# Two causal probability tiles through one packed transpose, with a reordered last pair of heads, in a fused attention and FFN kernel

## Chip, cores, metric

One Trainium2 chip, 8 cores. The metric is device time in microseconds (us) of the slowest core. Each core computes 256 query rows (every fourth row of one of the two sequences of 1024), and no core talks to another.

## What is computed

```python
x = x + _layernorm(_L0_attn_ref(_layernorm(x), W_Q, W_K, W_V, W_O))   # 16 heads of 128, causal, x: (2, 1024, 512)
x = x + _layernorm(_L0_ffn_ref(_layernorm(x), w1, w3, w2))

# attention
scores = jnp.einsum('bhse,bhme->bhsm', q, k) * scale
scores = jnp.where(causal, jnp.float32(-1000000000.0), scores)
pattern = jax.nn.softmax(scores, axis=-1)
z = jnp.einsum('bhsm,bhme->bhse', pattern, v)
out = jnp.einsum('bhse,hde->bsd', z, W_O)

# FFN: the three weights are cut to -s, 0, s, where s is the mean of |w|
g = jax.nn.silu(h1) * h3
return jnp.einsum('bsh,dh->bsd', g, w2q)
```

## The kernel before

Every fp32 product is made of three products of rounded halves (`TERMS`): an operand is kept as a high half, which ScalarE (ACT) rounds off from PSUM, and a low half, which VectorE (DVE) subtracts. So each result of TensorE (PE) passes through ACT and then DVE before PE may use it.

The order of work is written out by hand, once for each engine: `steps` for PE, `vector_steps` for DVE and `scalar_steps` for ACT (which GpSimd, POOL, follows too). Per head h the steps are:

- **S**: the scores. The 256 queries are two tiles of 128. Tile 0 sees the first 512 keys (PSUM bank `score[0]`), tile 1 sees all 1024 (`score[1]` the first half, `score[2]` the second). 9 matmuls (L1047). DVE finds each row's maximum, adding the mask in the causal halves (L844, L852), and ACT takes the exponentials, one per half (L655).
- **T**: the probabilities are transposed, 128 x 128 at a time, 4 per half and 12 per head (L1058), into `tp[0]`, `tp[1]` and `score[0]`. Halves 0 and 1 go to `pt_low`, the third to `pt_high` (L661, L858).
- **K, Q, V**: projections of the next head or pair (L997, L1009, L1027), run ahead so that they cover the wait for the softmax.
- **Z**: probabilities times values for the first 512 keys (L1081, L1082). **Y**: for the second 512 keys the probabilities weigh the tokens themselves (L1102, L1104), once per pair of heads, and **W** takes those sums through W_V (L1115, L1116) and adds them to Z. **O**: the output projection (L1134), which DVE scales by the softmax's sum and adds to `acc` (L903). **M**: in head 7 the means for the ternary cut (L1200), read by DVE at L886 and L888.
- **X**: the normalised row tile 0 is transposed for the FFN, which follows the last head.

Each core's queries are spread evenly, so a tile's 128 queries fall on four 128-key tiles as four blocks of 32 (`OWN`): a block g of a tile sees only key tiles 0 to g of its causal half. `Z`, `Y` already skip the blocks that are masked; the transposes and the exponentials of before do not.

Heads are numbered from 0; an even head and the odd one behind it are a pair. Some idle time of DVE inside the heads holds other work (`ROOM`): sums of |w| in heads 1 to 6, and the ternary cut of w1 and w3 in heads 8 to 13 (`CUT_COUNT`). SyncE issues all DMAs, in one order, written in the `block.sync` part.

Two lines that set what the change moves:

```python
ahead = [*s, ("K", h + 1, 0), *t, ("Q", h + 1, 0), ("K", h + 1, 1)]
pe.wait_ge(s_exp, 3 * h + part + 1)          # transpose_probs: half `part` is exponentiated
```

## Time and profile before

| | us |
|---|---|
| median of 3 runs | 370.99 (370.55 to 371.32) |
| the profiled execution, its own time | 371.19 |
| its span, slowest core (core 2) | 369.4 |
| spans of the eight cores | 366.4 to 369.4 |
| PE busy | 352.8 (96%) |
| DVE busy | 261.8 (71%) |
| ACT busy | 161.9 (44%) |
| POOL busy | 93.8 (25%) |

The span runs from the first to the last instruction of a core, and the execution's own time is 1.8 us longer. "PEclk" in a row is the clock that TensorE was granted, as a share of 2.4 GHz. The profile records the start of a matmul early and its end modelled, so where two groups follow each other the cost of the first is the distance between the two starts.

### The profile page before, as it was taken

To read this page: it belongs to the slowest core of one execution; us is meant where nothing else is said; L and a number is where in the kernel's file an instruction comes from. 1 tells how busy PE (TensorE), PEld (TensorE's weight loads), DVE (VectorE), ACT (ScalarE), POOL (GpSimd) and SP (SyncE) were. 2 spreads that over 40 slices of the span, in tenths; PEclk is the share of its full clock that TensorE was granted. 3 is DMA by queue.
4 is the path that set the end of the run, shared out by engine and by line. 5 is a ranking of instruction groups with operands and counts; after the bars stand their busy time and mean duration, and the time that the engine had idled before them with its cause. 6 is when DMAs were issued, how large, how long until landed. Compare 5 with 4: busy or idle time off the path is not lost.

```text
span 369.4 us, 5530 instructions; the slowest of 8 cores (366.4 to 369.4 us)
## 1 busy us (share of the span) xinstructions
PE 352.8 (96%) x2142; PEld 315.3 (85%) x2142; DVE 261.8 (71%) x543; ACT 161.9 (44%) x332; POOL 93.8 (25%) x83
## 2 busy tenths in 40 slices
PE   5799999999999999999999999999999998889994
PEld 5788989898989898988889998999889986678883
DVE  4863495879774857755679668967887575858875
ACT  1474662446235623653364426353636254322420
POOL 3343840242124122412240423041214011101001
PEclk9999999999999999999999999999999999989999
DMA  7993364120284021112021202120022007300001
GB/s 191 336 303 108 89 222 177 57 87 5 83 266 181 10 85 58 44 43 86 5 83 59 85 0 87 57 87 0 10 78 87 0 3 206 134 2 1 2 0 57
DMA packets 8650, 32.08 MB, mean 87 GB/s; under 512 B 944, under 2 KB 944, under 8 KB 7984
## 3 DMA queue, kind: packets, MB, share of 16 engines
q1 hardware_dynamic: 8624, 31.72, 26.9%
q8 instruction: 17, 0.28, 0.3%
q14 instruction: 9, 0.07, 0.1%
HBM read 31.20 MB, written 0.52 MB: 86 GB/s over the span
## 4 chain that ended last, share of the span: by engine, by line
PE 89%; DVE 5%; DMA 2%; ACT 2%; issue 1%; POOL 0%; SPq 0%; POOLq 0%; DVEq 0%
PE accum L1027 13%; PE accum L997 12%; PE score L997 11%; PE score L1047 8%; PE accum L1009 6%; PE tp L1102 6%; PE score L1217 4%; PE tp L1058 4%; PE accum L1134 3%; PE tp L1134 3%; PE tp L1104 3%; PE accum L1115 2%; PE accum L1243 2%; PE accum L1081 2%; PE score L1081 2%; PE score L1058 2%
## 5 line engine op out<-in xcount | busy, mean ns | idle before, releaser
L655 ACT ACTIVATE probs<-score,small 128x512 f32<-128x512 f32 x48 | 32.8, 686 | 50.6 <-DVE small L844 35.1
L517 POOL TENSOR_TENSOR w_kqo<-raw_kqo,w_kqo 128x512 fp32r<-128x512 f32 x16 | 20.8, 1298 | 129.2 <-ACT w_kqo L594 129.2
L1027 PE MATMUL accum<-w_v,tokens 128*128 128x256 f32 x384 | 52.3, 291 | 0.0
L1027 PEld LDWEIGHTS accum<-w_v,tokens 128*128 128x128 f32 x384 | 48.9, 197 | 0.0
L997 PE MATMUL score<-tokens,w_kqo 128*128 128x512 f32 x192 | 46.4, 390 | 0.0
L997 PE MATMUL accum<-tokens,w_kqo 128*128 128x512 f32 x192 | 46.4, 390 | 0.0
L997 PEld LDWEIGHTS accum<-tokens,w_kqo 128*128 128x128 f32 x192 | 36.0, 188 | 7.5
L997 PEld LDWEIGHTS score<-tokens,w_kqo 128*128 128x128 f32 x192 | 34.9, 188 | 6.5
L1047 PE MATMUL score<-keys,qt 128*128 128x512 f32 x144 | 36.0, 392 | 0.1
L507 POOL TENSOR_TENSOR w_kqo<-raw_kqo,w_kqo 128x1024 fp32r<-128x1024 f32 x14 | 33.6, 2400 | 8.8 <-ACT w_kqo L590 8.8
L527 POOL TENSOR_TENSOR w_v<-raw_v,w_v 128x1024 fp32r<-128x1024 f32 x7 | 16.8, 2405 | 65.8 <-ACT w_v L601 65.8
L1102 PE MATMUL tp<-by_rows 128*128 128x512 f32 (+1 forms) x116 | 32.2, 342 | 1.4 <-DVE by_rows L858 1.0
L858 DVE TENSOR_TENSOR pt_low<-tp,pt_low 128x512 fp32r<-128x512 f32 x32 | 22.1, 692 | 12.6 <-ACT pt_low L661 10.3
L1047 PEld LDWEIGHTS score<-keys,qt 128*128 128x128 f32 x144 | 26.4, 188 | 5.5 <-DVE keys L751 0.5
L1009 PE MATMUL accum<-tokens,w_kqo 128*128 128x256 f32 x192 | 26.7, 288 | 0.1
L1104 PE MATMUL tp<-by_rows 128*128 128x256 f32 (+1 forms) x116 | 26.8, 250 | 0.0
L751 DVE TENSOR_TENSOR keys<-score,keys 128x512 fp32r<-128x512 f32 x16 | 11.1, 692 | 22.1 <-ACT keys L606 22.1
L1102 PEld LDWEIGHTS tp<-by_rows 128*128 128x128 f32 x116 | 21.8, 188 | 3.2 <-DVE by_rows L858 1.2
L670 ACT ACTIVATE y_rows<-tp 128x256 fp32r<-128x256 f32 x29 | 11.2, 385 | 29.9 <-PE tp L1104 29.9
L1009 PEld LDWEIGHTS accum<-tokens,w_kqo 128*128 128x128 f32 x192 | 23.8, 188 | 0.5 <-issue 0.5
L606 ACT ACTIVATE values<-accum 128x512 fp32r<-128x512 f32 x16 | 9.5, 602 | 30.0 <-PE accum L1027 30.0
L1104 PEld LDWEIGHTS tp<-by_rows 128*128 128x128 f32 x116 | 22.1, 190 | 0.2
(144 smaller groups left out, 716.1 us busy)
## 6 DMA issues: line engine op xcount, KB each, us to landing
ternary_f<-w SPq DMA_DIRECT2D x3, 2816.0 KB, 11.9
raw_kqo<-wkqo SPq DMA_DIRECT2D x14, 512.0 KB, 3.6
raw_kqo<-wkqo SPq DMA_DIRECT2D x18, 256.0 KB, 2.7
raw_v<-wv SPq DMA_DIRECT2D x7, 512.0 KB, 3.3
ternary_f<-x SPq DMA_DIRECT2D x8, 256.0 KB, 6.2
tokens_f<-w SPq DMA_DIRECT2D x1, 1536.0 KB, 8.7
tokens_f<-w SPq DMA_DIRECT2D x1, 1280.0 KB, 11.5
raw_v<-wv SPq DMA_DIRECT2D x2, 256.0 KB, 6.1
```

The lines of the kernel that those rows point to most:

```text
L507: nc.gpsimd.tensor_tensor(w_kqo[:, n % 2, 1, 0:2 * D], raw_kq(n), f32(w_kqo[:, n % 2, 0, 0:2 * D]), ALU.subtract).then_inc(s_kq, 1)
L517: nc.gpsimd.tensor_tensor(w_kqo[:, n % 2, 1, 2 * D:3 * D], raw_kqo[:, 2 * D:3 * D], f32(w_kqo[:, n % 2, 0, 2 * D:3 * D]), ALU.subtract).th ...
L655: nc.scalar.activation(probs[:, half_of(n)], score[n][:, :], ACT.Exp, bias=negmax[:, t:t + 1], scale=-1.0 if half == t else 1.0, accum_out ...
L858: nc.vector.tensor_tensor(lo, t_bank(op[2]), f32(hi), ALU.subtract).then_inc(s_t_free, 1)
L997: ins = nc.tensor.matmul(bank(op)[:, :], w_kqo[:, head % 2, a, c * E:(c + 1) * E], xnt[:, b, c, half_of(half)], start=(c == 0 and n == 0), ...
L1009: ins = nc.tensor.matmul(dst, w_kqo[:, head % 2, a, D + c * E:D + (c + 1) * E], own[:, b, c, :, 0:OWN], start=(c == 0 and n == 0), stop=(c ...
L1027: ins = nc.tensor.matmul(bank(op)[:, k * 2 * E:(k + 1) * 2 * E], xnt[:, a, c, q_tile(2 * part + k)], w_v[:, pair % 2, b, c * 2 * E:(c + 1) ...
L1047: ins = nc.tensor.matmul(score[tile + half][:, :], qt[:, a, q_tile(tile)], kt[:, b, half_of(half)], start=(n == 0), stop=(n == 2))
L1058: ins = nc.tensor.transpose(tbank[part][:, j * P:(j + 1) * P], probs[:, part * HALF + j * P:part * HALF + (j + 1) * P], identity[:, :])
L1102: nc.tensor.matmul(sums[:, :, first:P], x_rows[:, 0, j, q_tile(c)], p[:, :, first:P], start=(j == 0), stop=False)
L1104: ins = nc.tensor.matmul(sums[:, 0:2, first:P], x_rows[:, 1, j, q_tile(c)], p[:, 0:2, first:P], start=False, stop=(j == HK - 1))
L1134: ins = nc.tensor.matmul(bank(op)[:, :], zt[:, h % 2, a, q_tile(t)], w_kqo[:, (h + 1) % 2, b, 2 * D:3 * D], start=(n == 0), stop=(n == 2))
```

## The change

**Packing.** Each tile's causal half is a staircase: block g of 32 rows needs key tiles 0 to g. The change loads the first four token tiles in reverse order, so that tile 0's staircase is turned round (its mask `mask_low` is built from 4 small DMAs and 4 memsets, and key tile j of that half is needed by the blocks whose rows lie the other way), and writes both staircases into one `probs` of 5 key tiles. The exponentials of tile 0 go there first, as one 128 x 512 instruction into columns 128 to 640. Those of tile 1's causal half then overwrite the corner that tile 0 does not need, as four instructions of 32 rows with 128, 256, 384 and 512 columns. The first half of tile 1 goes into its own 512 columns. So a head has 9 transposes where it had 12: 4 of tile 1's first half, now first, and 5 of the packed tile, of which the last is its own step (T, 2). All land in one tensor `pt`, where Y and Z read them; the counts and widths of their matmuls stay.

**Order.** In a head, Q(h+1) stands between the first four transposes and the other five. M stands behind the first two Y steps and uses `score[0]`. Head 13's two O steps move from the end of head 13 into head 15. In head 14 the second K goes between the transposes and Q behind them. In head 15 Z, O and Y are in another order, the four transposes no longer alternate with them, and W of both heads of the last pair is made chunk by chunk, each behind the Y chunk that it needs. The ternary cuts are shared out otherwise (`CUT_COUNT`, `ROOM`). ACT's copy of the last output weights moves from the end of head 14 to behind head 15's transposes.

**DMAs.** w3 is loaded in two pieces around another load; the residual and the output move in 5 DMAs each, 4 of 32 rows and one of 128, since tile 0's rows are turned round. The load of w2 for the cut waits for Q(15) instead of the second K(15).

```diff
-    ahead = [*s, ("K", h + 1, 0), *t, ("Q", h + 1, 0), ("K", h + 1, 1)]
+    ahead = [*s, ("K", h + 1, 0), t[0], ("Q", h + 1, 0), t[1], t[2], ("K", h + 1, 1)]
     if h == HEADS - 2:
-        return ahead
+        return [*s, ("K", h + 1, 0), t[0], ("K", h + 1, 1), t[1], t[2], ("Q", h + 1, 0)]
...
-        return [("Z", h - 1, 0), s[0], ("Z", h - 1, 1), s[1], t[0], ("O", h - 1, 0), ("Z", h, 0), t[1], ("O", h, 0), t[2],
-                ("Z", h, 1), *[("Y", h // 2, c) for c in range(C)], ("W", h - 1, 1), ("W", h, 1), ("O", h - 1, 1),
-                ("X", h, 0), ("O", h, 1)]
+        return [("O", h - 2, 0), s[0], s[1], ("O", h - 2, 1), ("Z", h - 1, 0), ("Z", h - 1, 1), t[0], t[1], t[2],
+                ("Z", h, 1), ("Z", h, 0), ("O", h - 1, 0), ("Y", h // 2, 0), ("O", h, 0),
+                *[("Y", h // 2, c) for c in range(1, C)], ("W", h - 1, 1), ("W", h, 1), ("O", h - 1, 1), ("X", h, 0),
+                ("O", h, 1)]
...
-    return ahead + mean + [y[0], y[1], ("Z", h, 0), y[2], y[3], ("half V", pair + 1, 1), ("W", h - 1, 0), ("V", pair + 1, 1),
+    return ahead + [y[0], y[1], *mean, ("Z", h, 0), y[2], y[3], ("half V", pair + 1, 1), ("W", h - 1, 0), ("V", pair + 1, 1),
...
-ROOM = ({("S", 2): (4, 2), ("K", 1): (4, 3)},
-        {("S", 2): (4, 2), ("Q", 0): (2, 0), ("Y", 3): (2, 1)})
+ROOM = ({("S", 2): (4, 2), ("K", 1): (4, 2)},
+        {("S", 2): (4, 2), ("T", 2): (2, 0), ("Y", 3): (2, 1), ("W", 0): (0, 1)})
...
+                        if t == 0:
+                            nc.scalar.activation(probs[:, P:LOW], score[0][:, :], ACT.Exp, bias=negmax[:, 0:1], scale=-1.0,
+                                                 accum_out=rowsum[:, 0:1]).then_inc(s_exp, 1)
+                        else:
+                            nc.scalar.activation(probs[:, LOW:LOW + HALF], score[1][:, :], ACT.Exp, bias=negmax[:, 1:2],
+                                                 scale=1.0, accum_out=rowsum[:, 1:2]).then_inc(s_exp, 1)
+                            act.wait_ge(s_exp, EXPS * h + 1)
+                            for g in range(HK):
+
+                                rows = slice(g * OWN, (g + 1) * OWN)
+                                nc.scalar.activation(probs[rows, 0:(g + 1) * P], score[2][rows, 0:(g + 1) * P], ACT.Exp,
+                                                     bias=negmax[rows, 1:2], scale=-1.0, accum_out=rowsum[rows, 2:3]
+                                                     ).then_inc(s_exp, 1)
...
-                pe.wait_ge(s_exp, 3 * h + part + 1)
-                for j in range(HK):
...
+                pe.wait_ge(s_exp, EXPS * h + (2 if part == 0 else EXPS))
+                first = (LOW, 0, HALF)[part]
+                for j in range(1 if part == 2 else HK):
...
-                pe.wait_ge(s_t_free, 3 * h + (1 if h >= HEADS - 2 and t == 0 else 2))
+                pe.wait_ge(s_t_free, 3 * h + (1 if h >= HEADS - 2 and t == 1 else 3))
...
+            def project_last():
+
+                for c in range(C):
+                    pe.wait_ge(s_y_free, C * (PAIRS - 1) + c + 1)
+                    for lane in range(2):
+                        z = z_bank(("W", LAST - 1 + lane, 1))[:, :, 0:P]
```

How the order of instructions moves, at three places. `score0` is a buffer of `score`, and so on. First PE in an even head, from the scores to the last projection. Before:

```order
L1047 MATMUL score2<-keys,qt 128x512 x2
L997 MATMUL accum1<-tokens,w_kqo 128x512 [waits s_acc_free,s_kq]
L997 MATMUL accum1<-tokens,w_kqo 128x512 x11
L1058 MATMUL tp0<-identity,probs 128x128 [waits s_exp,s_acc_free]
L1058 MATMUL tp0<-identity,probs 128x128 x3
L1058 MATMUL tp1<-identity,probs 128x128 [waits s_exp,s_acc_free]
L1058 MATMUL tp1<-identity,probs 128x128 x3
L1058 MATMUL score0<-identity,probs 128x128 [waits s_exp]
L1058 MATMUL score0<-identity,probs 128x128 x3
L1009 MATMUL accum0<-tokens,w_kqo 128x256 [waits s_acc_free]
L1009 MATMUL accum0<-tokens,w_kqo 128x256 x11
L997 MATMUL score2<-tokens,w_kqo 128x512 x12
```

PE in the same place, after:

```order
L1096 MATMUL score2<-keys,qt 128x512 x2
L1044 MATMUL accum1<-tokens,w_kqo 128x512 [waits s_acc_free,s_kq]
L1044 MATMUL accum1<-tokens,w_kqo 128x512 x11
L1110 MATMUL tp0<-identity,probs 128x128 [waits s_exp,s_acc_free]
L1110 MATMUL tp0<-identity,probs 128x128 x3
L1056 MATMUL accum0<-tokens,w_kqo 128x256 [waits s_acc_free]
L1056 MATMUL accum0<-tokens,w_kqo 128x256 x11
L1110 MATMUL tp1<-identity,probs 128x128 [waits s_exp,s_acc_free]
L1110 MATMUL tp1<-identity,probs 128x128 x3
L1110 MATMUL score0<-identity,probs 128x128 [waits s_exp]
L1044 MATMUL score2<-tokens,w_kqo 128x512 x12
```

Three transposes into `score0` are gone, and Q's 12 matmuls stand ahead of the five of the packed tile, which wait for all the exponentials.

Second, ACT in an even head, from the exponentials to the copy of K. Before:

```order
L655 ACTIVATE probs,small<-score0,small 128x512 [waits s_negmax]
L655 ACTIVATE probs,small<-score1,small 128x512 [waits s_negmax]
L655 ACTIVATE probs,small<-score2,small 128x512
L661 ACTIVATE pt_low<-tp0 128x4x128 [waits s_t]
L606 ACTIVATE keys<-accum0 128x512 [waits s_acc]
```

ACT in the same place, after:

```order
L687 ACTIVATE probs,small<-score0,small 128x512 [waits s_negmax]
L690 ACTIVATE probs,small<-score1,small 128x512 [waits s_negmax]
L696 ACTIVATE probs,small<-score2,small 32x128 [waits s_exp]
L696 ACTIVATE probs,small<-score2,small 32x256
L696 ACTIVATE probs,small<-score2,small 32x384
L696 ACTIVATE probs,small<-score2,small 32x512
L702 ACTIVATE by_rows<-tp0 128x4x128 [waits s_t]
```

One instruction has become four, and the copies of the transposed tiles and of K stand behind all of them.

Third, PE in head 15 around the transposes, after (before, each of the three transposes stood between Z and O steps of the two heads):

```order
L1110 MATMUL tp0<-identity,probs 128x128 [waits s_exp]
L1110 MATMUL tp0<-identity,probs 128x128 x3
L1110 MATMUL tp1<-identity,probs 128x128 [waits s_exp,s_acc_free]
L1110 MATMUL tp1<-identity,probs 128x128 x3
L1110 MATMUL score0<-identity,probs 128x128 [waits s_exp]
L1133 MATMUL accum0<-by_rows,values 128x2x128 [waits s_acc_free,s_t_free]
```

Nothing stands between the first four transposes and the packed tile's five, and Z(15, 1) follows them at once.

## Rows read from the trace of the kernel before

**Rows 1.** The page's busy time of each engine over the span

```profile
PE 352.8 (96%) x2142; PEld 315.3 (85%) x2142; DVE 261.8 (71%) x543; ACT 161.9 (44%) x332; POOL 93.8 (25%) x83
```

**Rows 2.** Waits of PE: who for whom, us in total, times, longest

```profile
PE accum L1115 <- DVE y_rows L808: 1.4, 1, 1.4
PE tp L1102 <- DVE by_rows L858: 1.0, 1, 1.0
PE accum L1081 <- issue: 0.8, 1, 0.8
PE score L1217 <- DVE tokens L776: 0.7, 1, 0.7
PE tp L1058 <- ACT probs L655: 0.7, 1, 0.7
PE tp L1102 <- DVE small L888: 0.4, 1, 0.4
```

**Rows 3.** Windows, core 2, of pairs 2 and 3: length, busy by engine, PEclk, DMA, GB/s

```profile
106.23:144.00 37.77, 37.77 (x239) 34.17 (x239) 24.11 (x52) 17.71 (x37) 9.80 (x6) 1.00 0.31 106
144.00:182.57 38.57, 38.18 (x241) 34.47 (x241) 25.00 (x58) 17.71 (x37) 9.80 (x6) 1.00 0.18 55
```

**Rows 4.** Timeline of PE in head 4: start, us, instructions

```profile
106.06 2.20 PE L1047 MATMUL score<-keys,qt 128*128 128x512 f32 x9
108.11 2.89 PE L997 MATMUL accum<-tokens,w_kqo 128*128 128x512 f32 x12
110.83 1.04 PE L1058 MATMUL tp<-identity,probs 128*128 128x128 f32 x8
111.71 0.60 PE L1058 MATMUL score<-identity,probs 128*128 128x128 f32 x4
112.06 1.67 PE L1009 MATMUL accum<-tokens,w_kqo 128*128 128x256 f32 x12
113.57 2.89 PE L997 MATMUL score<-tokens,w_kqo 128*128 128x512 f32 x12
...
120.38 2.23 PE L1047 MATMUL score<-keys,qt 128*128 128x512 f32 x9
```

**Rows 5.** Timeline of ACT, the exponentials of head 4 and one of head 5

```profile
109.90 0.69 ACT L655 ACTIVATE probs<-score,small 128x512 f32<-128x512 f32 x1 [1.38 <-DVE small L852]
110.49 0.19 ACT L655 ACTIVATION_READ_ACCUMULATOR probs<-score,small 128x1 f32 x1
110.58 0.68 ACT L655 ACTIVATE probs<-score,small 128x512 f32<-128x512 f32 x1
111.15 0.20 ACT L655 ACTIVATION_READ_ACCUMULATOR probs<-score,small 128x1 f32 x1
...
124.11 0.69 ACT L655 ACTIVATE probs<-score,small 128x512 f32<-128x512 f32 x1 [0.73 <-DVE small L852]
```

**Rows 6.** Groups of ACT by form: two widths of one function, and the copy

```profile
L661 ACT ACTIVATE pt_low<-tp 128x512 fp32r<-128x512 f32 x32 | 19.2, 599 | 3.8 <-PE tp L1058 3.0
...
L690 ACT ACTIVATE keys_f<-score,small 128x512 f32<-128x512 f32 x4 | 2.8, 690 | 11.1 <-PE score L1217 5.7 <-PE accum L1217 5.4
...
L690 ACT ACTIVATE keys_f<-score,small 128x384 f32<-128x384 f32 x2 | 1.2, 582 | 4.1 <-PE accum L1217 2.1 <-PE score L1217 2.0
```

**Rows 7.** Groups of DVE by form: the low half of a transposed tile

```profile
L858 DVE TENSOR_TENSOR pt_low<-tp,pt_low 128x512 fp32r<-128x512 f32 x32 | 22.1, 692 | 12.6 <-ACT pt_low L661 10.3
```

**Rows 8.** Timeline of PE, the last pair: output, values and scores

```profile
294.37 1.53 PE L1134 MATMUL accum<-w_kqo,zt 128*128 128x512 f32 x6
...
307.56 0.28 PE L1081 MATMUL accum<-pt_low,values 128*128 128x256 f32 x1
...
308.43 1.60 PE L1047 MATMUL score<-keys,qt 128*128 128x512 f32 x6
```

**Rows 9.** Windows of PE alone, 324 to 327 us, core 0 and core 2

```profile
324.00:327.00 3.00, 3.00 (x24) 1.00 0.00 0
...
324.00:327.00 3.00, 3.00 (x16) 0.56 0.00 0
```

More of the change, by code:

```diff
@@ L48 @@
 LAST = HEADS - 1
+PACKED = HK + 1
+LOW = PACKED * P
+EXPS = 2 + HK
 EARLY = (("V", 0, 0), ("V", 0, 1), ("K", 0, 0), ("Q", 0, 0), ("K", 0, 1))
@@ L307, in bank @@
             if kind == "K":
-                return score[2] if part else accum[2]
+                return accum[2] if part == 0 else score[1] if n == LAST else score[2]
             if kind == "M":
-                return tp[1]
+                return score[0][:, 0:3]
             if kind == "Y":
                 return (tp[1], score[1], score[2], score[0])[part] if n == PAIRS - 1 else tp[part % 2]
-            if n < HEADS - 2:
+            if n < HEADS - 2 and op not in (("O", LAST - 2, 0), ("O", LAST - 2, 1)):
                 if kind == "O":
@@ L317, in bank @@
             if kind == "O":
-                return {(LAST - 1, 0): bank(("Q", LAST, 0)), (LAST, 0): tp[0], (LAST - 1, 1): accum[2], (LAST, 1): tp[1]}[n, part]
-            return accum[2] if part == 0 else bank(("K", LAST, 0)) if n == LAST - 1 else bank(("Q", LAST, 0))
+                return tp[1] if part and n != LAST - 1 else accum[2]
+            if part == 0:
+                return bank(("Q", LAST, 0)) if n == LAST - 1 else tp[0]
+            return bank(("K", LAST, 0)) if n == LAST - 1 else bank(("Q", LAST, 0))
         def full(op):
@@ L808, in split_sums @@
                 nc.vector.tensor_tensor(lo, cross, place, ALU.add).then_inc(free, 1)
+            nc.vector.memset(mask_low[:, :], 0.0).then_inc(s_blank, 1)
+            dve.wait_ge(s_blank, 1)
+            for g in range(1, HK):
+                nc.vector.memset(mask_low[g * OWN:(g + 1) * OWN, 0:g * P], MASKED).then_inc(s_blank, 1)
             x_statistics(0, 2)
@@ L1043, in scores @@
                 for half in range(tile + 1):
-                    if half == 1:
+                    if tile and half == (h < LAST):
                         pe.wait_ge(s_acc_free, done(("K", h, 1)))
@@ L1055, in transpose_probs @@
                     pe.wait_ge(s_acc_free, done(("O", h - 2, part)))
-                pe.wait_ge(s_exp, 3 * h + part + 1)
-                for j in range(HK):
-                    ins = nc.tensor.transpose(tbank[part][:, j * P:(j + 1) * P],
-                                              probs[:, part * HALF + j * P:part * HALF + (j + 1) * P], identity[:, :])
+                elif h == LAST and part == 1:
+                    pe.wait_ge(s_acc_free, done(("O", h - 2, 1)))
+                pe.wait_ge(s_exp, EXPS * h + (2 if part == 0 else EXPS))
+                first = (LOW, 0, HALF)[part]
+                for j in range(1 if part == 2 else HK):
+                    ins = nc.tensor.transpose(tbank[part][:, j * P:(j + 1) * P], probs[:, first + j * P:first + (j + 1) * P],
+                                              identity[:, :])
                 ins.then_inc(s_t, 1)
@@ L1189, in _ @@
                         weigh_tokens(op)
-                    elif op[0] == "W":
+                    elif op == ("W", LAST, 1):
+                        project_last()
+                    elif op[0] == "W" and op[1] < LAST - 1:
                         project_weighed(op)
@@ L1198, in _ @@
                         pe.wait_ge(s_totals, 1)
-                        pe.wait_ge(s_t_free, 3 * h + 2)
-                        nc.tensor.matmul(bank(op)[:, 0:3], ones[:, :], totals, start=True, stop=True).then_inc(s_acc, 1)
+                        pe.wait_ge(s_t_free, 3 * h + 3)
+                        nc.tensor.matmul(bank(op), ones[:, :], totals, start=True, stop=True).then_inc(s_acc, 1)
             def up(i):
```

166 lines of the change are left out of this document (96 added, 70 removed).

## The prediction

> **What bounds the kernel now.** I read the page's busy times first: PE is busy 96% of the span and DVE, next, 71% [rows 1], so almost any time that PE does not need is a gain. Then the waits of PE [rows 2]: six single waits, 5.0 us in all, and not one of them recurs from head to head. Five of them, 4.6 us, are in the last pair of heads and where the FFN begins; the sixth, 0.4 us, is the one for the means in head 7. Then the windows of two pairs of heads [rows 3]: 37.77 us with PE busy for 37.77. So in the heads only what PE issues counts, and ACT (17.71 us of 37.77) and DVE have room, provided that no result comes too late. The pair with the means takes 38.57 us, 0.80 more. Last the timeline of one head [rows 4, 5], which shows how much room each result has.
>
> **Term 1, transposes removed.** Eight of them lie between the starts at 110.83 and 111.71, 0.11 us each [rows 4]. Three fewer per head are 0.33 us; in heads 0 to 13 that is 14 x 0.33 = **4.6 us**, all on PE's path. Heads 14 and 15 come under term 4. The matmuls of Z and Y keep their number and widths and read strided columns as they did; nothing for them.
>
> **Term 2, the new wait for the exponentials.** The five packed transposes may start when the last of the block exponentials is done. In head 4 the scores start at 106.06 and the exponential of tile 1's first half at 109.90, 3.84 later; the next follows 0.68 behind it, so instruction and accumulator read together cost about the instruction's own 0.69 [rows 5]. The blocks start at +4.52. No exponential of another width is in the trace, but another ACT function goes from 690 ns at 512 columns to 582 at 384, 108 ns for 128 columns [rows 6]. By that slope the four take 0.37, 0.47, 0.58 and 0.69. The last starts at +5.94 and its read ends 0.57 + 0.20 later [rows 5], at +6.7. PE: four transposes from 110.83 (+4.77), 0.44, then Q, 1.51 (112.06 to 113.57) [rows 4], so the five are due at +6.7. With some 0.05 for the semaphore PE waits about 0.05 in an even head. Odd heads reach the exponential at +3.73 (124.11 less 120.38) [rows 4, 5], so there is no wait. Seven even heads make **+0.35 us**. Bounds: the blocks can hardly take less than by this slope, which leaves 0; and if each block's exponential and read stood one behind the other, 2.1 for the four would be 2.9 (2.1 plus 4 x 0.20), 0.7 more in every head. I take the slope, since the pair of rows nearest to it, two 512-wide exponentials back to back, shows the read hidden; the other end is a rival below.
>
> The Trainium skill ("ScalarE: Activation LUTs", What ACT_TABLE_LOAD costs) puts an ACTIVATE with a per-partition bias at about 280 ns plus 0.833 ns per column, whatever the function, with neighbours overlapping by 93 ns. By that each of the four, and the first half before them, is 20 ns longer than above (706 against the row's 686 at 512), the wait 0.1 us longer in an even head, and the sum about 0.9 us higher. The row for 512 decides for me.
>
> What waits behind these exponentials on ACT: the copy of the first four transposes, then K, the output weights, the packed tile, Q and the single last tile. They start at +6.6 where they started at about +5.4 before. At 0.50 per 512-wide copy (0.60 each, less an overlap of 0.1) [rows 6] the last tile's copy ends near +9.1. DVE's part follows each by 0.7 [rows 7] and is done near +9.95, while Z or Y is due after the second K, 7.3 + 2.73 = +10.0. So that wait is also near zero, with a margin of 0.05, which is thin. K and Q are not read before the next head, at +14.3 (120.38 less 106.06). POOL's split of the weights for head h+2 starts about a microsecond later and has some 5 us in hand. DVE's sums and cuts stand where DVE is idle; the cut moved behind the first W of head 9 fits to within 0.1. Nothing for these.
>
> **Term 3, the means.** M now comes after two Y steps and in a bank that they do not use, so PE need not wait for DVE to read it: of the 0.80 us more that its pair takes [rows 3], M itself and its weight loads keep about 0.25. **-0.55 us**, of which 0.4 is the wait in the rows [rows 2].
>
> **Term 4, the last pair.** Six more transposes go: -0.66. The waits were 4.6 us: 0.7 for an exponential, 0.8, 1.0 for a DVE split, 1.4 for the Y sums, 0.7 at the FFN's first matmul [rows 2]. Moving head 13's two O steps takes work from a full place and puts it where PE waited: six matmuls, 294.37 to about 295.8 [rows 8]; it adds nothing. What waits come after:
> - S(15, 0) behind Q's split: 0.4 of ACT and 0.4 of DVE after Q's end, less one O step of 0.7 that stands before it: 0.25.
> - The packed transposes of head 15 behind the exponentials. These are ready 6.1 to 6.6 after the scores start, as in an odd head; before them PE has the scores 2.05 [rows 4], O 0.7, two Z steps 1.7 (one is 307.56 to 308.43 [rows 8]) and four transposes 0.44, together 4.9. 1.2, of which part is pipeline drain: 1.1.
> - Z(15, 1) behind the split of the first four, whose copy stands on ACT behind all exponentials: copy 0.6 and split 0.7 [rows 6, 7] against 0.55 of transposes: 0.65.
> - The last W chunk behind Y's last split. DVE has the output row, its statistics and the residual between the Y splits and is late by 1.3, as before (1.4); three of the four chunks now run first, but the weights wait for the same split.
> - O(14, 1) 0.1 and the FFN's first matmul 0.6, the same chain as before.
>
> Together 4.0 against 4.6: -0.6, and with the transposes **-1.3 us**. Bounds for the waits: 3.0 (the chunked W hides another microsecond) and 5.5 (every wait a half longer), so term 4 lies between -2.3 and +0.2. The middle is from the chain itself.
>
> ACT's copy for the last output weights no longer stands ahead of K(15)'s copy waiting for its DMA. The DMAs: mask and w3 are wanted at head 0 and 1 and are issued many microseconds earlier; four 32-row stores go out with tile 0, while tile 1 is computed; the last store is one DMA, as now. DVE's memsets stand where it waits for the first token tile. Nothing for all of these. The FFN is unchanged.
>
> **Sum.** -4.6 + 0.35 - 0.55 - 1.3 = **-6.1 us**. The profiled execution took 371.19, 0.2 above the median of 370.99; the sum gives 365.1 for it and **364.9** for the median. A measurement of this kernel can tell about 0.2% (0.74 us) from no change.
>
> **A second unknown: TensorE's clock in the last pair.** Core 2 was granted 0.56 of the full clock on average between 324 and 327 us, so mostly the 1.2 GHz level, just behind the 1.4 us wait for the Y sums; core 0 had 1.00, so 2.4 GHz, in the same window of the same program [rows 9]. It costs core 2 about 3.0 x 0.44 = 1.3 us, and the time is that of the slowest core. My sum leaves it as it is.
>
> **Rivals.**
> 1. *The clock.* For: the waits move. If no core falls to 1.2 GHz in the last pair, another 1.3 us goes: 363.6. If it falls earlier, behind the two waits of head 15 that now stand close together, and stays for longer, 1.3 to 1.5 come on top: 366.3. Against both: the wait for the last Y split stays in length and place. 0.15 for the first, 0.08 for the second.
> 2. *ACT's chain is longer by 0.1 to 0.2 per head*, through the narrow exponentials or the copies behind them. For: both margins above are within 0.05 us, and the interpolation is from another function. Against: the 512-wide rows. 0.15 x 15 heads = 2.3 us: 367.1. 0.17. (The rule quoted above would land in this case, at 365.8.)
> 3. *The blocks are slow: slower than before.* If the four exponentials run one after another with their reads, or if each costs as much as a 512-wide one whatever its columns (4 x 0.69 = 2.8), the packed transposes start 0.7 us late in all 16 heads: +11 us, 376. It decides where the four together take 2.1 + 6.1/16 = 2.5 us. For: every block has a small instruction of its own behind it and uses 32 lanes of 128. Against: the read is hidden in the rows. 0.04.
> 4. *The change does not deliver*: PE works the same time, since transposes are hidden behind the load of weights of their neighbours or the Z and Y matmuls pay for the new layout. Against: 0.11 us per transpose is a distance between starts. 371, 0.04.
>
> **Chances.** Forecast 0.52, clock 0.23, longer chain 0.17, slow blocks 0.04, no gain 0.04. Faster 0.92, the same 0.04, slower 0.04. The range takes in the clock's two ends, term 4's bounds and the longer chain: 362.6 to 367.4.
>
> **What would show it.** PE busy in the heads' windows: a pair at 37.1 us with idle time under 0.15. The four exponentials' starts: 0.37, 0.47, 0.58 apart. Waits of PE for ACT's `probs`: at most 0.1 in even heads, one of about 1.1 in head 15; none for M. The FFN as long as before. I am wrong if a wait recurs in every head by more than 0.2, if a pair takes longer than 37.5, or if the last pair, from the scores of head 14 to the first FFN matmul, is not about 1.3 us shorter once the moved O steps are set off.

## The result: slower by 1.8%

The changed kernel took 377.81 us (median, 377.4 to 391.44) against 371.13 for the kernel before (370.55 to 371.46): ratio 1.0179 [1.0162, 1.0196]. 364.9 had been forecast, so the chance of 0.92 stood on the wrong side, and the time lies 10 us above the range. The 391.44 is an execution in which two cores of one die ran at a lower clock (0.90); the ratio leaves such executions out, here and below.

The profiled execution took 377.4 and its slowest core, core 3, spans 375.6. Its stretches, read from the starts of the scores in TensorE's timeline, beside the forecast's terms laid on core 2 of before (-4.8 in the heads from terms 1 to 3; two O steps, 1.36, moved from head 13 to the tail; term 4 there):

| stretch, us | before, core 2 | forecast | after, core 3 |
|---|---|---|---|
| start to the first scores | 30.09 | 30.09 | 28.59 |
| heads 0 to 13 | 265.65 | 259.5 | 269.03 |
| scores of head 14 to the first FFN matmul | 34.39 | 34.45 | 38.35 |
| the rest, FFN | 39.27 | 39.27 | 39.63 |
| span | 369.4 | 363.3 | 375.6 |

Of the 12.3 that are missing, 9.5 lie in the heads and 3.9 in the last pair; the FFN is 0.4 longer, and the start to the first scores, 1.5 shorter on this core, takes off the rest.

The windows of pairs 2 and 3 on core 3, which answer to [rows 3]:

```profile
105.72:144.28 38.56, 38.04 (x233) 33.30 (x232) 23.02 (x53) 20.61 (x49) 9.77 (x6) 1.00 0.30 91
144.28:183.18 38.90, 38.31 (x235) 33.55 (x234) 24.16 (x59) 20.62 (x49) 9.80 (x6) 1.00 0.17 54
```

A pair takes 38.56 where it took 37.77 and 37.1 was forecast. Six transposes are gone, the clock is 1.00, and TensorE is idle or stalled for longer than they took. ACT's busy time went from 17.71 to 20.61. The pair with the means is now only 0.34 above its neighbour, where it was 0.80 above.

TensorE's waits after, core 3, as in [rows 2]:

```profile
PE tp L1110 <- ACT probs L696: 4.3, 11, 1.5
...
PE accum L1165 <- DVE y_rows L849: 1.3, 1, 1.3
PE accum L1133 <- DVE by_rows L905: 0.4, 1, 0.4
```

A wait that recurs is new: 11 times for the block exponentials. It shows 0.35 in an even head, which is half of what the head lost. The rest is in the timeline of head 4 (compare [rows 4]):

```profile
105.72 2.20 PE L1096 MATMUL score<-keys,qt 128*128 128x512 f32 x9
107.75 2.88 PE L1044 MATMUL accum<-tokens,w_kqo 128*128 128x512 f32 x12
110.48 0.63 PE L1110 MATMUL tp<-identity,probs 128*128 128x128 f32 x4
110.86 1.68 PE L1056 MATMUL accum<-tokens,w_kqo 128*128 128x256 f32 x12
112.90 0.63 PE L1110 MATMUL tp<-identity,probs 128*128 128x128 f32 x4 [0.35 <-ACT probs L696]
113.36 0.27 PE L1110 MATMUL score<-identity,probs 128*128 128x128 f32 x1
113.39 3.01 PE L1044 MATMUL score<-tokens,w_kqo 128*128 128x512 f32 x12
116.37 0.47 PE L1133 MATMUL accum<-by_rows,values 128*128 128x512 f32 x1
...
120.51 2.23 PE L1096 MATMUL score<-keys,qt 128*128 128x512 f32 x9
```

The packed transposes start at +7.18, where the forecast had them due at +6.7. From the second K (113.39) to Z (116.37) it is 2.98 instead of the 2.73 of the working. Behind a single transpose this distance is 2.84 where nothing is late (111.57 to 114.41 in the run with one exponential below), so 0.14 of it is a wait for the copies and splits of the transposed tiles, which hides in the distance without being shown as a wait.

ACT in the same head (compare [rows 5]):

```profile
109.55 0.69 ACT L690 ACTIVATE probs<-score,small 128x512 f32<-128x512 f32 x1 [1.39 <-DVE small L899]
110.14 0.19 ACT L690 ACTIVATION_READ_ACCUMULATOR probs<-score,small 128x1 f32 x1
110.23 0.35 ACT L696 ACTIVATE probs<-score,small 32x128 f32<-32x128 f32 x1
110.49 0.19 ACT L696 ACTIVATION_READ_ACCUMULATOR probs<-score,small 32x1 f32 x1
110.70 0.47 ACT L696 ACTIVATE probs<-score,small 32x256 f32<-32x256 f32 x1
111.07 0.19 ACT L696 ACTIVATION_READ_ACCUMULATOR probs<-score,small 32x1 f32 x1
111.29 0.57 ACT L696 ACTIVATE probs<-score,small 32x384 f32<-32x384 f32 x1
...
111.98 0.68 ACT L696 ACTIVATE probs<-score,small 32x512 f32<-32x512 f32 x1
112.57 0.18 ACT L696 ACTIVATION_READ_ACCUMULATOR probs<-score,small 32x1 f32 x1
112.78 0.60 ACT L702 ACTIVATE by_rows<-tp 128x512 fp32r<-128x512 f32 x1
113.27 0.60 ACT L640 ACTIVATE keys<-accum 128x512 fp32r<-128x512 f32 x1
113.89 0.63 ACT L628 ACTIVATE w_kqo<-raw_kqo 128x512 fp32r<-128x512 f32 x1
```

Each instruction is as long as forecast (0.35, 0.47, 0.57, 0.68). The distances between their starts are not: 0.47, 0.59, 0.69, 0.80 instead of 0.37, 0.47, 0.58, 0.69. Behind the first half the next instruction comes 0.09 after the start of the row-sum read (110.14 to 110.23), behind a block 0.21. The four together take 2.55 instead of 2.1. Further down, the copy of the output weights follows K's by 0.62 where two copies are otherwise 0.48 to 0.50 apart.

### The profile page after: what moved, and what is told of

Read it like the earlier page. It is cut to its first block, busy times and chain, and to the rows that moved or that the text cites. A ratio compares the mean times of both kernels' runs of the same rounds, so it can differ in the third digit from the quotient of the medians.

```text
span 375.6 us, 5548 instructions; the slowest of 8 cores (371.5 to 375.6 us)
## 1 busy us (share of the span) xinstructions
PE 356.8 (95%) x2094; PEld 310.7 (83%) x2094; DVE 259.0 (69%) x547; ACT 185.5 (49%) x428; POOL 93.3 (25%) x83
## 4 chain that ended last, share of the span: by engine, by line
PE 66%; DVE 14%; ACT 14%; issue 3%; DMA 2%; SPq 0%; POOLq 0%; DVEq 0%; POOL 0%
PE accum L1074 13%; PE score L1044 12%; ACT probs L696 9%; PE tp L1153 6%; PE score L1288 4%; PE accum L1203 3%; ACT probs L690 3%; PE tp L1154 3%; PE tp L1110 3%; PE tp L1203 3%; DVE score L899 3%; PE accum L1133 2%; PE accum L1044 2%; DVE small L895 2%; PE score L1096 2%
## 5 line engine op out<-in xcount | busy, mean ns | idle before, releaser
L1044 PE MATMUL score<-tokens,w_kqo 128*128 128x512 f32 x192 | 47.9, 398 | 0.0
L905 DVE TENSOR_TENSOR by_rows<-tp,by_rows 128x512 fp32r<-128x512 f32 x32 | 22.1, 691 | 33.1 <-ACT by_rows L702 33.0
L696 ACT ACTIVATE probs<-score,small 32x128 f32<-32x128 f32 (+1 forms) x64 | 33.1, 518 | 1.2
L1153 PE MATMUL tp<-by_rows 128*128 128x512 f32 (+1 forms) x116 | 33.3, 352 | 0.0
L687 ACT ACTIVATE probs<-score,small 128x512 f32<-128x512 f32 x16 | 11.1, 692 | 34.4 <-DVE small L891 34.4
L1153 PEld LDWEIGHTS tp<-by_rows 128*128 128x128 f32 x116 | 22.4, 193 | 4.3 <-DVE by_rows L905 2.9
L1110 PE MATMUL tp<-identity,probs 128*128 128x128 f32 x128 | 20.3, 282 | 4.8 <-ACT probs L696 4.3
```

The source lines that it names most:

```text
L696: nc.scalar.activation(probs[rows, 0:(g + 1) * P], score[2][rows, 0:(g + 1) * P], ACT.Exp, bias=negmax[rows, 1:2], scale=-1.0, accum_out=r ...
L905: nc.vector.tensor_tensor(lo, t_bank(op[2]), f32(hi), ALU.subtract).then_inc(s_t_free, 1)
L1044: ins = nc.tensor.matmul(bank(op)[:, :], w_kqo[:, head % 2, a, c * E:(c + 1) * E], xnt[:, b, c, half_of(half)], start=(c == 0 and n == 0), ...
L1110: ins = nc.tensor.transpose(tbank[part][:, j * P:(j + 1) * P], probs[:, first + j * P:first + (j + 1) * P], identity[:, :])
L1153: nc.tensor.matmul(sums[:, :, first:P], x_rows[:, 0, j, q_tile(c)], p[:, :, q], start=(j == 0), stop=False)
```

## The experiments

Fifteen kernels were run. Theory A: ACT's chain (the exponentials and the copies behind them) is too late and nothing else is wrong. Theory B: the packed layout, the order or the clock is slow by itself. All edits are to the changed kernel unless said.

**One exponential for the four.** Tile 0's probabilities are wrong by it, since the packed corner is overwritten.

```diff
-                            for g in range(HK):
-
-                                rows = slice(g * OWN, (g + 1) * OWN)
-                                nc.scalar.activation(probs[rows, 0:(g + 1) * P], ...
+                            nc.scalar.activation(probs[:, 0:HALF], score[2][:, :], ACT.Exp, bias=negmax[:, 1:2], scale=-1.0,
+                                                 accum_out=rowsum[:, 2:3]).then_inc(s_exp, 1)
```

> The changed kernel, with tile 1's causal half exponentiated by one 128 x 512 instruction in the place of the four of 32 rows. It overwrites columns that tile 0 needs, so the probabilities of tile 0 are not the reference's; the amount of work of all other engines stays. Theory A (ACT's chain of exponentials and the copies behind it are late in every head): the packed transposes are free to start 5.3 us after the scores, before PE comes to them at 6.7, both waits of a head go, an even head falls from 14.78 to about 14.0 us and an odd one from 23.76 to about 23.15, and the time from 377.8 to 365 to 367 us. Theory B (PE itself has become slower, through the new layout that Z and Y read or through its clock): heads stay near 14.8 and 23.8 and the time above 375 us.

364.33, ratio 0.9811 [0.9781, 0.9841]. The pair on core 1:

```profile
104.46:141.60 37.14, 37.14 (x234) 33.40 (x232) 23.12 (x53) 17.30 (x37) 9.81 (x6) 1.00 0.34 106
```

And from its second K to Z in head 4:

```profile
111.57 3.00 PE L1040 MATMUL score<-tokens,w_kqo 128*128 128x512 f32 x12
114.41 0.39 PE L1129 MATMUL accum<-by_rows,values 128*128 128x512 f32 x1
```

37.14 with TensorE busy throughout: the forecast's 37.1. The stretches are 29.85, 259.18, 32.27 and 39.6. B falls; layout and order bring all that was forecast once ACT is in time.

**The blocks without row sums** (`accum_out` left out; the softmax's sum is wrong).

> The changed kernel, with the four 32-row exponentials left as they are but without their row sums, so no accumulator read follows them; tile 1's softmax sum is wrong. If the read and the gap of 0.21 us behind it are what makes the block exponentials longer than forecast (theory A1): distances of about 0.25, 0.37 and 0.47 us, the last done 6.3 us after the scores, no wait left, even head about 14.0, odd 23.15, 366 us. If 32-row instructions cost the extra 0.12 us whether or not a read follows (theory A2): distances of 0.37 to 0.6 and an even head of 14.1 to 14.3 us, 367 to 370 us.

371.65, ratio 1.0012 [0.9999, 1.0025]. The four take 2.14 us, almost exactly the forecast's 2.1, and even so the pair takes 37.79. Both readings put down for this run were too low (366, and 367 to 370): the even head took 14.4. So the reads cost 0.1 each, the excess between the blocks is still there, and the working behind the blocks had no margin: at 2.14 the heads were already 0.65 per pair too long.

**Four instructions of 128 rows by 128 columns** side by side (tile 0's probabilities are wrong).

> The changed kernel, with the four exponentials of 32 rows replaced by four of all 128 rows and 128 columns each, side by side, each with its row sum and read. It overwrites what tile 0 needs, so tile 0's probabilities are wrong, and tile 1's sum is incomplete. If the gap of 0.21 us behind a read comes from the 32 rows (A2), here it is 0.09, and the four start 0.35 us apart; if it comes from the sequence of exponential and read itself (A1), it is 0.21 and they start 0.47 apart.

364.19 (one execution), heads of 14.01 and 23.13. The instructions are 0.34 apart, with 0.09 behind each read, and K's copy and that of the weights are 0.48 apart. Four instructions with four reads cost nothing on TensorE's path; something in those of 32 rows does.

**ACT and DVE take the copies of the transposed tiles first.**

```diff
-    order = [*s, t[0], ("K", h + 1, 0), ("o", h + 1, 0), t[1], ("Q", h + 1, 0), t[2]]
+    order = [*s, *t, ("K", h + 1, 0), ("o", h + 1, 0), ("Q", h + 1, 0)]
```

> The changed kernel, with ACT and DVE taking the three transposed tiles of a head ahead of K, the output weights and Q (heads 0 to 13). Theory A: PE's wait for the exponentials stays (about 0.5 us in an even head, 0.2 in an odd one), and the wait of Z and Y for the last transposed tile, which the profile does not show as idle time but as a second K that takes 2.98 us for 2.73, goes: even head 14.5, odd 23.5, time 374 to 375 us. If the second K stays at 2.98 us, it is slow for a reason of its own.

375.18, ratio 1.0102 [1.0075, 1.0128]. Head 4's packed transposes still wait (0.33), but K to Z is 2.81 instead of 2.98, and the head takes 14.54 instead of 14.79. So the hidden wait at Z was the copies' and is real; with what follows it in the head it makes 0.25 of the 0.78 lost there, the smaller part.

**The blocks in the kernel before**, which keeps its 12 transposes and its order (the block part of the change alone; nothing is left out).

> The kernel before with only the exponentials by query blocks put in (four instructions of 32 rows for tile 0's causal half instead of one of 128, in its own columns; all its transposes stay). If the four instructions behind one another are what costs (theory A, with 0.12 us more behind each): the chain ends about 0.69 to 2.55 us, 1.9 later, where its third transposes have no such slack, so 1.0 to 1.9 us a head more, 386 to 398 us. If the slow part is the packed layout or the order of the changed kernel (theory B): within 1 us of the kernel before.

Ratio 1.0617 [1.0596, 1.0638], heads of 15.84 and 24.85 where before had 14.32 and 23.46. Its one large recurring wait, on core 1:

```profile
PE score L1069 <- ACT probs L665: 18.2, 15, 1.3
```

The third transposes start at +7.07 after the scores there, where they stood at +5.65. The late end of the blocks is the same whatever the layout. In the changed kernel it costs half of this (1.42 a pair over 37.14, against 2.91). The likely reason is its order, with Q between the transposes; no run has that order alone.

**The last pair's chunk-wise W alone, in the kernel before** (`project_last` and nothing else).

> The kernel before with the chunk-wise W of the last pair alone. The prediction had 0.6 us for the shorter waits there, and 0.66 for transposes that this run keeps: 0.3 to 0.9 us faster, ratio 0.9975 to 0.9992, if the last pair is bound by the waits for W; same within 0.2 us if the copies or the clock set the end there; slower if the smaller pieces let the granted clock fall again on more cores.

369.29, ratio 0.9957 [0.9941, 0.9974], so 1.6 us, more than expected. Core 2 between 320 and 328 us, before and with this edit:

```profile
320.00:328.00 8.00, 6.61 (x39) 6.27 (x39) 4.66 (x14) 1.71 (x5) 0.80 (x2) 0.79 0.00 0
```

```profile
320.00:328.00 8.00, 7.14 (x45) 5.75 (x44) 6.50 (x15) 3.16 (x6) 0.14 (x1) 1.00 0.01 2
```

The 1.4 us wait for the Y sums is gone, and so is the loss of clock: before, four cores (2, 3, 4, 6) had 0.79 in this window, now none. From the scores of head 14 to the FFN, core 0, whose clock was 1.00 in both, went from 32.81 to 31.95, and core 2 from 34.39 to 32.07. So in these two executions 0.9 came from the waits and another 1.5 from the clock on core 2, the slowest before. In the changed kernel, with its other order of Z, O and Y, the same W did not remove this wait: it is 1.3 to 1.5 us there.

**What in the 32-row blocks costs?** First the number of rows:

> The four instructions of the causal half all take the same 32 rows and 128 columns each, so neither the first partition nor the width changes from one to the next (the probabilities of tile 0 are wrong, and the four row sums are not used). Theory A2 (an instruction of 32 rows leaves more time behind it): the next one starts 0.21 us after the start of the row-sum read, 0.47 apart, as in the changed kernel. Rival: the extra 0.12 us came from the change of the first partition or of the width from one instruction to the next; then 0.09 behind the read and 0.34 to 0.35 apart, as with four instructions of 128 rows.

```profile
108.66 0.34 ACT L696 ACTIVATE probs<-score,small 32x128 f32<-32x128 f32 x1
108.92 0.18 ACT L696 ACTIVATION_READ_ACCUMULATOR probs<-score,small 32x1 f32 x1
109.01 0.34 ACT L696 ACTIVATE probs<-score,small 32x128 f32<-32x128 f32 x1
```

> As the run with the same 32 rows, but 64 rows. If the extra time belongs to every instruction that takes fewer than all 128 rows, 0.21 us behind the read, 0.47 apart; if it grows as the rows fall, between 0.09 and 0.21; if only the 32 rows have it, 0.09 and 0.34.

0.34 to 0.35 apart in both, 0.09 behind the read; 364.58 and 364.53 (one execution each, as in all runs of this series). A2, which I held after the run with four quarters, falls: few rows cost nothing. Then the moving row against the changing width:

```diff
                                 rows = slice(g * OWN, (g + 1) * OWN)
-                                nc.scalar.activation(probs[rows, 0:(g + 1) * P], score[2][rows, 0:(g + 1) * P], ACT.Exp,
-                                                     bias=negmax[rows, 1:2], scale=-1.0, accum_out=rowsum[rows, 2:3]
+                                nc.scalar.activation(probs[rows, q_tile(g)], score[2][rows, q_tile(g)], ACT.Exp,
+                                                     bias=negmax[rows, 1:2], scale=-1.0, accum_out=rowsum[rows, 2 + g:3 + g]
...
```

> Four instructions of 32 rows by 128 columns in columns of their own, as in the run with the same 32 rows (where the next one started 0.09 us behind the start of the read), but with the first row moving from 0 to 32, 64 and 96. Theory A3 (the extra 0.12 us is paid where the first row of an instruction differs from that of the one before): 0.21 us behind each of the four reads, the copy of the first transposes included, and the four take 1.8 to 1.9 us together. Rival A4 (it belongs to widths that change, or to outputs that begin at the same column): 0.09 us, 0.34 apart.

```profile
108.77 0.34 ACT L696 ACTIVATE probs<-score,small 32x128 f32<-32x128 f32 x1
109.02 0.19 ACT L696 ACTIVATION_READ_ACCUMULATOR probs<-score,small 32x1 f32 x1
109.23 0.36 ACT L696 ACTIVATE probs<-score,small 32x128 f32<-32x128 f32 x1
109.50 0.19 ACT L696 ACTIVATION_READ_ACCUMULATOR probs<-score,small 32x1 f32 x1
```

> Four instructions on the same 32 rows, of 32, 96, 128 and 256 columns side by side. Theory A3: 0.09 us behind each read as with equal widths. Rival A4, in its form that the changing width costs: 0.21 us behind the read where the next width differs from the last.

A3 holds: with the moving row 0.21 behind each read and 1.89 for the four; with changing widths on fixed rows 0.09 behind each. The whole excess is paid where the first row changes. The moving row alone took 367.21, fixed rows 364.0 to 364.6; two of its cores had a mean clock of 0.973 and 0.974, so not all of the difference is in the heads (0.14 a pair).

The 0.62 between K's copy and the weights' went the same way: 0.62 with the moving row, 0.47 to 0.48 with fixed rows, although neither copy moves. Two more runs looked for its cause.

> As the run with the moving first row, but the four instructions are copies with a constant scale instead of exponentials, so that they read nothing from SBUF (the probabilities of tile 0 are wrong). Theory A5: an instruction of ScalarE starts only when the one before has finished where its rows begin at another group of 32 than the last input from the same memory, or the last output, did. It says that the distance from the copy of K to the copy of the output weights, 0.62 us in the changed kernel and in the run with the moving row and 0.47 to 0.48 where the rows stay, is the same thing: the weights' copy is the first instruction to read SBUF after the last block, whose bias began at row 96. So here, without a bias, that distance is 0.47 to 0.50, while the four starts and the first copy of the transposes still come 0.10 to 0.12 us later than they would with fixed rows (by score and output). The rival, that the 0.62 comes from the chain being late or from the moving rows in some other way: it stays at 0.60 or more.

It took 367.85. The distance stayed 0.62, so A5 in this form, through the bias alone, falls. But the reads of the row sums now came late themselves:

```profile
107.69 0.25 ACT L696 ACTIVATE probs<-score 32x128 f32<-32x128 f32 x1
107.85 0.18 ACT L696 ACTIVATION_READ_ACCUMULATOR probs<-score 32x1 f32 x1
108.06 0.27 ACT L696 ACTIVATE probs<-score 32x128 f32<-32x128 f32 x1
108.34 0.20 ACT L696 ACTIVATION_READ_ACCUMULATOR probs<-score 32x1 f32 x1
```

The first read starts 0.16 behind its instruction, the second 0.28, after it has ended.

> As the run with the moving first row and no bias, but without the row sums, so that nothing in the four instructions touches SBUF as an input. In that run the later reads of the row sum had started 0.28 us behind their instruction instead of 0.16, and the copy of the output weights still came 0.62 behind the copy of K. Theory A6: the read of a row sum counts as an input from SBUF at its own first row, so it was held itself, and left ScalarE's last SBUF input at row 96. Then without bias and without reads nothing is left at row 96: the distance from the copy of K to that of the weights is 0.47 to 0.50, while the four starts and the first copy of the transposes still show a hold each, about 0.25 to 0.30 apart. Rival: 0.62 stays, and comes from the moving rows in some other way.

```profile
108.67 1.13 ACT L696 ACTIVATE probs<-score 32x128 f32<-32x128 f32 x4
109.83 0.60 ACT L702 ACTIVATE by_rows<-tp 128x512 fp32r<-128x512 f32 x1
110.32 0.59 ACT L640 ACTIVATE keys<-accum 128x512 fp32r<-128x512 f32 x1
110.80 0.63 ACT L628 ACTIVATE w_kqo<-raw_kqo 128x512 fp32r<-128x512 f32 x1
```

Four in 1.16, 0.29 apart, the weights' copy 0.48 behind K's, and 363.14 in all. That fits A6: with no bias and no read, nothing is left behind at row 96 in SBUF, and the 0.62 is gone. With the bias and without the reads (the blocks without row sums) it was 0.61 to 0.62. ACT's chain also ends earlier here (K's copy at +6.2 in an even head, +6.9 with the moving row), but the lateness of the chain is an unlikely cause: in the run below that adds on VectorE in the changed kernel's order, K's copy stands at +6.6 and the distance is 0.48.

**The packing without moving rows** (nothing is left out). ACT takes each causal half in one instruction of 128 rows, and DVE adds the overlapping 384 columns (the masked ones are exactly zero):

```diff
+                            nc.scalar.activation(probs[:, HALF:2 * HALF], score[2][:, :], ACT.Exp, bias=negmax[:, 1:2],
+                                                 scale=-1.0, accum_out=rowsum[:, 2:3]).then_inc(s_exp, 1)
...
+                        dve.wait_ge(s_exp, EXPS * h + 2)
+                        nc.vector.tensor_tensor(probs[:, 0:3 * P], probs[:, 0:3 * P], probs[:, HALF + P:2 * HALF], ALU.add
...
-    ahead = [*s, ("K", h + 1, 0), t[0], ("Q", h + 1, 0), t[1], t[2], ("K", h + 1, 1)]
+    ahead = [*s, ("K", h + 1, 0), ("Q", h + 1, 0), *t, ("K", h + 1, 1)]
```

The first of the two runs keeps the changed kernel's order, the second has the new one (last two lines).

> As the run with the addition on VectorE, but with the changed kernel's own order of transposes and projections on the three engines. The first transposes then wait for the third exponential instead of the second, about 0.69 us later. Theory A: this wait shows in the chain of each head unless the K projection covers it, 0.3 to 0.7 a head, so 368 to 374 us; theory B makes no difference between the two orders beyond that and has both at 371 or above.

373.0, ratio 1.0047 [1.0032, 1.0062]: the first transposes wait 0.51 for the third exponential, as expected.

> The packing kept, the 32-row instructions gone: ScalarE takes each causal half in one instruction of 128 rows by 512 columns into columns of its own, and VectorE adds the 384 columns of tile 1 that overlap onto tile 0's (the masked ones are exactly zero after the exponential, so that the sum is the packed tile); TensorE takes the next head's K and Q projections before the transposes, and the two other engines follow that order. Theory A (only the late end of ScalarE's chain stood against the gain): the pair of heads at 37.1 to 37.4 us as with one exponential in the place of the four, 364 to 366 us, faster than both kernels, ratio 0.982 to 0.987. Theory B (the packed layout itself is slow): the pair stays at 38 or above, 371 or more. A third way: the addition on VectorE (some 0.5 us, beside 14 us per head of which VectorE has about 70% busy) sits ahead of the copies out of PSUM and delays them, and then the wait moves to the splits of T: 37.6 to 38, 367 to 370.

371.14, ratio 0.9989 [0.9978, 1.0]. Heads 0 to 7 are at 13.99 and 23.13, the forecast's; heads 8 to 13 at 15.4 and 24.0. In heads 8 to 13 DVE has the ternary pieces, and they stand ahead of the splits of T. DVE in head 8, then POOL in the same stretch:

```profile
200.95 1.66 DVE L834 SCALAR_TENSOR_TENSOR ternary<-ternary_f,small,is_less 128x512 fp32r<-128x512 f32 x1
202.52 0.68 DVE L904 TENSOR_TENSOR by_rows<-tp,by_rows 128x512 fp32r<-128x512 f32 x1
...
203.98 1.81 DVE L910 TENSOR_TENSOR small<-small 128x1 f32<-128x1 f32 x1
```

```profile
200.50 1.56 POOL L552 TENSOR_TENSOR w_kqo<-raw_kqo,w_kqo 128x512 fp32r<-128x512 f32 x1 [10.15 <-ACT w_kqo L629]
203.37 2.40 POOL L542 TENSOR_TENSOR w_kqo<-raw_kqo,w_kqo 128x1024 fp32r<-128x1024 f32 x1 [1.32 <-ACT w_kqo L625]
```

The third form of the expectation came true, for these heads; how much of it is the pieces themselves and how much the stall beside GpSimd was not separated. One piece was then put ahead of the addition, where DVE waited 0.84 for ACT:

```diff
-ROOM = ({("S", 2): (4, 2), ("K", 1): (4, 2)},
+ROOM = ({("S", 2): (4, 1), ("K", 1): (4, 2)},
...
+                        for k in cuts[:1]:
+                            ternary(k)
+                        cuts = cuts[1:]
                         dve.wait_ge(s_exp, EXPS * h + 2)
```

> As the run with the addition on VectorE; only the cutting of the second W into ternary values is placed otherwise in heads 8 to 13: one piece goes ahead of the addition, where VectorE waits 0.84 us for ScalarE anyway, and one behind it, instead of two behind it. In that run the pairs of heads 0 to 7 took 37.12 us, as forecast, and those of heads 8 to 13 39.4, with the two pieces and a stall beside GpSimd's instruction ahead of the splits of T. If these pieces were the cause: pairs of 37.1 to 37.4 in heads 8 to 13, 5 to 7 us off the 371.1, so 364 to 366, faster than the kernel before, ratio 0.981 to 0.987. If it was something else that begins with head 8 (the clock, a transfer, ScalarE): pairs stay above 38.5 and the time above 369.

**364.09** (363.96 to 364.41), ratio 0.9805 [0.9791, 0.9819]: 7 us faster than the kernel before and 13.7 faster than the change, with every product still made. Pairs 1, 2, 4 and 5 are at 37.11 to 37.15 us on all cores.

## Why the prediction was wrong, step by step

- **What bounds the kernel**: right. TensorE's path and the readiness of single results decided every run.
- **Term 1**, -4.6: right. An even head went from 14.32 to 14.01 and an odd one from 23.46 to 23.13 where ACT was in time.
- **Term 2**, +0.35: the step that failed. The four blocks were priced by a slope over columns, with distances as between two 512-wide instructions. The durations held; the distances did not, since each of the four followers begins at another group of 32 rows. The four took 2.55 us instead of 2.1, and the weights' copy came 0.14 late. In head 4 (the changed kernel less the one with a single exponential) the packed transposes start 0.53 later, Z comes 0.14 more behind the second K, and 0.11 lies in small pieces around them, 0.78 in all. An odd head, put at nothing, lost 0.64. Over heads 0 to 13 that is 9.85 us where 0.35 was forecast. The bounds, 0 and +0.7 a head, held the even head only nearly; the value was taken at the wrong end.
- **The margins** in term 2 were the second failure, though the text called them thin. By time of the four blocks, a pair took 37.14 at 1.36 us (four quarters), 37.28 at 1.89 (moving rows), 37.79 at 2.14 (no row sums), 38.56 at 2.55. The path begins to follow somewhere between 1.36 and 1.89 us, and from 1.89 on it follows at nearly twice the rate, as it runs through both heads of a pair. The forecast's 2.1 already lay past the knee: at 2.14 it is 0.65 a pair or 4.5 us in the sum. That is an upper figure, since the run at 2.14 also has the 0.14 at the weights' copy, which the forecast did not know of.
- **The Trainium skill's rule** ("ScalarE: Activation LUTs", What ACT_TABLE_LOAD costs), +0.9 us in the sum, pointed the right way with a tenth of the size. The 128-wide exponentials of 128 rows took 369 ns against 387 by it, the 512-wide ones 690 against 706: the row decided rightly here.
- **Term 3**, -0.55: right. Head 7 is 0.26 longer than other odd heads (23.39 to 23.13), 0.78 before.
- **Term 4**, -1.3: right in sign where ACT was in time. With one exponential core 1 took 32.27 from head 14's scores to the FFN, against 32.8 plus the moved 1.36 on a core of before that kept its clock: -1.9, inside its bounds. In the changed kernel the waits of head 15 on core 0 were 1.47 for the exponentials (1.1 forecast), 0.77 at Z(15, 1) (0.65) and 1.44 for the Y sums (1.3), so most of the gain in waits was gone there.
- **The clock** (rival 1) did come on top. Core 3 after:

```profile
312.00:320.00 8.00, 6.14 (x38) 5.55 (x36) 3.00 (x10) 5.29 (x15) 1.27 (x1) 0.73 0.72 221
320.00:328.00 8.00, 8.00 (x36) 7.13 (x36) 4.57 (x10) 1.33 (x4) 0.79 (x2) 0.63 0.00 0
```

Core 5 after, 8 us later:

```profile
328.00:336.00 8.00, 7.01 (x25) 5.03 (x26) 5.98 (x13) 2.39 (x4) 1.58 (x4) 0.79 0.01 2
```

Cores 2 and 3 lost the clock between 312 and 328 us (0.63 to 0.81), behind the 1.47 us wait for the exponentials of head 15. The other six kept 1.00 there and fell later, behind the wait for the Y sums: 0.79 between 328 and 336 us, as core 3 a second time. Core 3's stretch from head 14 to the FFN is 38.35, that of core 5 33.87. The rival had this fall as its dearer end, +1.3 to +1.5. On the core that set the time the stretch came 3.9 over the forecast, the longer waits included, and the four executions behind the ratio all have a core with a mean clock of 0.970 to 0.973. That a wait brings the fall is not shown. All eight cores had both waits, and two fell behind the first and seven behind the second; with one exponential, where only the second is left (1.46), two fell (0.87 and 0.89 between 312 and 320 us); before, behind a wait of 1.4, four. What the chunk-wise W took away on four cores at once in the kernel before, with that wait, is the strongest case for waits in the tail being what costs the clock; why only some cores fall stays open.
- **Rival 3** is what happened, for another reason. It had reads that are not hidden, 376, and a turning point at 2.5 us for the four. The four took 2.55 and the time was 377.8; but the reads are nearly hidden where the rows stay fixed (0.09 us behind the start of the read), and by the run at 2.14 us, whose time equals before's, the turning point was 2.1. It had been given 0.04, mostly since the only pair of rows that bore on it showed two instructions that start at the same row.

## What to carry to other kernels

An instruction on part of the rows is priced by what its neighbours touch, not by its shape alone: a row for two equal instructions says nothing on four that begin at different rows. When a chain's slack is worked out to 0.05 us, the sum belongs at the far end of its bounds, as a miss of any size then recurs in every head; here 0.6 to 0.8 us in each of 14 heads, with the last pair and its clock, turned 6 us of gain into nearly 7 us of loss. And the packing itself was worth having: with the overlap added by an idle engine, its filler work placed where it waits anyway, it gives 7 us.

## What the runs showed of the hardware

- **ScalarE holds an instruction whose first row differs.** It then starts 0.12 us later, when the one before has ended (0.21 instead of 0.09 us behind the start of the row-sum read). Every run fits this reading, which is an inference: the first row of the score or of the output (no run tells which of the two) is compared with that of the last instruction, and an input from SBUF with the last input from SBUF, for which a bias and also the read of a row sum count. It explains 0.62 us between two copies that never move (the second is the first to read SBUF after a block at row 96), the same without the bias or without the reads, and 0.48 without both. The Trainium skill ("VectorE: DVE Perf Modes", Two Vector instructions with no wait between them) describes such held instructions for VectorE, by groups of 32 rows and with inputs and output remembered apart. The runs here show it on ScalarE, for first rows 32 apart, the only step tried; that the read of a row sum counts as an input is my inference from two runs, and differs from the page's account for VectorE, where that read has no input.
- **VectorE stood still until GpSimd was done.** A small addition with both inputs in SBUF, 0.15 us elsewhere, took 1.81 and ended at 205.79; GpSimd's instruction ran from 203.37 to 205.77. A 128 x 512 one took 1.66 instead of 0.75 beside another. The split of a transposed tile, which reads PSUM and SBUF, kept its 0.67 (203.19 to 203.86) although GpSimd's instruction of 203.37 had begun. The Trainium skill ("SBUF — State Buffer", Who interferes with whom) says that a VectorE instruction with two SBUF inputs contends with a GpSimd instruction that reads SBUF; the trace agrees (1.81 us beside one, 0.15 elsewhere).
- **A matmul's wait can be missing from the list of waits**: 0.14 us at Z in an even head and 0.16 at Y in an odd one (2.98 and 2.99 from the second K's start, against 2.84 and 2.83 with one exponential) showed only as a longer distance between starts.
